# Cross-attention stack: row maxima subtracted on GpSimd and the exponential taken behind the turn in the last layer, scores in a pool of five PSUM banks

### What does this kernel compute?

```python
# layer 3 (the last), H=256, 32 query heads, 8 key heads, head size 8
q, k, v = hidden @ Wq + bq, encoder @ Wk + bk, encoder @ Wv + bv
scores = einsum('bkgld,bksd->bkgls', q, k) / sqrt(8) + mask   # 128 x 128 for each head
attn = softmax(scores, axis=-1)
out = einsum('bkgls,bksd->bkgld', attn, v).reshape(b, l, H) @ Wo + bo
x = out + hidden
return (x - mean(x)) * rsqrt(var(x) + 1e-6) * gamma + beta
# layer 0: 16 heads of 64, 256 keys; layer 1: 16 heads, 256 keys, an MLP of 1024 behind it
# layer 2: 16 heads, 128 keys, an MLP of 1024 behind it
```

### What does the change do?

In the last layer GpSimd adds the negated row maxima to the scaled scores, a half of 128 x 512 at a time (`shift`); TensorE turns the shifted scores, and ScalarE takes the exponential of a turned half in one instruction, out of PSUM, in place of the copy. The exponentials for each head are gone from that layer. In layers 1 to 3 the scores no longer have fixed banks: each half is an entry in the list of bank uses, and scores and all other products share five banks, given out by a list that is laid out anew. Work is put in a new order on TensorE, VectorE, ScalarE and GpSimd from the end of layer 0 on. The set of multiplications by values and ones, the scaling and the maxima stay what they were. The diff is cut to its core: the lists of calls are shown for ScalarE's and GpSimd's last layer only.

```diff
+BANKS = 5
+SHIFTED = 3
...
-        banks = (ps_w[:, 0, :], ps_w[:, 1, :], ps_s[:, 1, 0, :])
+        banks = (ps_w[:, 0, :], ps_w[:, 1, :], ps_s[:, 1, 0, :], ps_s[:, 0, 0, :], ps_s[:, 0, 1, :])
...
             def scores(layer, b, u):
 
-                n = number(layer, b, u)
-                if n > N0:
-
-                    pe.wait_ge(scaled_halves, 2 * (n - N0))
-                for mm in (scores1, scores2, scores3)[layer - 1](b, u):
-                    mm.then_inc(scores_halves, 1)
+                names = [f"s{layer}_{b}_{v}_{half}" for v in ((u, u + 1) if layer in PAIRED else (u,)) for half in range(2)]
+                dst = [begin(name) for name in names]
+                for name, mm in zip(names, (scores1, scores2, scores3)[layer - 1](b, u, dst)):
+                    end(name, mm)
...
                     if layer == 1:
                         pe.wait_ge(probs_halves, 2 * (n - N0) + 2)
+                    elif layer >= SHIFTED:
+                        pe.wait_ge(shifted_halves, 2 * (n - number(SHIFTED, 0, 0)) + half + 1)
                     else:
                         pe.wait_ge(exp_halves, 2 * (n - N0) + half + 1)
                     pe.wait_ge(pt_copied[half], n)
...
-            def scores3(b, g):
+            def scores3(b, g, dst):
                 copied(f"q3_{b}")
                 pe.wait_ge(k3_m_ready[b], 1)
                 pair, e = divmod(g, 2)
-                last = [None, None]
-                for half in range(2):
-                    own = quadrant(e * 2 + half)
-                    last[half] = pe.matmul(ps_s[:, 0, half, :], q_st[own, b, pair, :],
-                                           k_m3[own, b].rearrange("p h s -> p (h s)"), start=True, stop=True)
-                return last
+                own = [quadrant(e * 2 + i) for i in range(len(dst))]
+                return [pe.matmul(dst[i], q_st[own[i], b, pair, :], k_m3[own[i], b].rearrange("p h s -> p (h s)"),
+                                  start=True, stop=True) for i in range(len(dst))]
...
                 n = number(layer, b, u)
                 for half in halves:
-                    dve.wait_ge(scores_halves, 2 * (n - N0) + half + 1)
+                    name = f"s{layer}_{b}_{u}_{half}"
+                    src = ready(name)
                     pv = split_heads(layer, probs[:, n % 4, half * 512:(half + 1) * 512])
-                    nc.vector.scalar_tensor_tensor(pv, split_heads(layer, ps_s[:, 0, half, :]), SCALE3 if layer == 3 else 1.0,
-                                                   mask_of(layer, b).broadcast_to(list(pv.shape)), ALU.mult,
-                                                   ALU.add).then_inc(scaled_halves, 1)
+                    copied(name, nc.vector.scalar_tensor_tensor(pv, split_heads(layer, src), SCALE3 if layer == 3 else 1.0,
+                                                                mask_of(layer, b).broadcast_to(list(pv.shape)), ALU.mult,
+                                                                ALU.add))
 
             def row_max(layer, b, u, halves=(0, 1)):
                 n, heads = number(layer, b, u), 2 if layer == 1 else 4
                 for half in halves:
-                    dve.wait_ge(scaled_halves, 2 * (n - N0) + half + 1)
-                    nc.vector.tensor_reduce(negmax[:, n % 4, half * heads:(half + 1) * heads],
-                                            split_heads(layer, probs[:, n % 4, half * 512:(half + 1) * 512]), AX.X, ALU.max,
-                                            negate=True).then_inc(max_halves, 1)
+                    name = f"s{layer}_{b}_{u}_{half}"
+                    wait_copied(name)
+                    src = probs[:, n % 4, half * 512:(half + 1) * 512]
+                    nc.vector.tensor_reduce(negmax[:, n % 4, half * heads:(half + 1) * heads], split_heads(layer, src), AX.X,
...
                 for half in halves:
                     act.wait_ge(pt_ready[half], n + 1)
-                    nc.scalar.copy(pt[:, number(layer, b, u) % 2, half, :], ps_t[:, half, :]).then_inc(pt_copied[half], 1)
+                    if layer >= SHIFTED:
+                        ins = nc.scalar.activation(pt[:, n % 2, half, :], ps_t[:, half, :], ACT.Exp)
+                    else:
+                        ins = nc.scalar.copy(pt[:, n % 2, half, :], ps_t[:, half, :])
+                    ins.then_inc(pt_copied[half], 1)
...
             gelus(2, 1, 1)
-            exps(3, 0, 0, (0,))
-            exps(3, 0, 0, (1,))
-            exps(3, 0, 1, (0,))
-            exps(3, 0, 1, (1,))
+            copy_turned(3, 0, 0, (0,))
             copy_turned(3, 0, 0, (1,))
-            copy_turned(3, 0, 0, (0,))
-            exps(3, 0, 2, (0,))
-            exps(3, 0, 2, (1,))
-            copy_turned(3, 0, 1, (1,))
             copy_q3(1)
             copy_turned(3, 0, 1, (0,))
-            exps(3, 0, 3, (0,))
-            exps(3, 0, 3, (1,))
+            copy_turned(3, 0, 1, (1,))
             copy_turned(3, 0, 2, (1,))
-            exps(3, 1, 0, (0,))
             copy_turned(3, 0, 2, (0,))
-            exps(3, 1, 0, (1,))
             copy_turned(3, 0, 3, (1,))
             copy_turned(3, 0, 3, (0,))
-            exps(3, 1, 1, (0,))
-            exps(3, 1, 1, (1,))
             copy_turned(3, 1, 0, (1,))
             copy_turned(3, 1, 0, (0,))
-            exps(3, 1, 2, (0,))
             copy_turned(3, 1, 1, (1,))
             copy_turned(3, 1, 1, (0,))
-            exps(3, 1, 2, (1,))
-            exps(3, 1, 3, (0,))
             copy_turned(3, 1, 2, (0,))
+            load_table(ACT.Exp, 3)
             copy_turned(3, 1, 2, (1,))
-            exps(3, 1, 3, (1,))
             copy_turned(3, 1, 3, (0,))
             copy_turned(3, 1, 3, (1,))
 
...
+            def shift(layer, b, u, half):
+
+                n = number(layer, b, u)
+                pool.wait_ge(max_halves, 2 * (n - N0) + half + 1)
+                pv = probs[:, n % 4, half * 512:(half + 1) * 512].rearrange("p (h s) -> p h s", h=4)
+                top = negmax[:, n % 4, half * 4:(half + 1) * 4]
+                nc.gpsimd.tensor_tensor(pv, pv, top.unsqueeze(2).broadcast_to(list(pv.shape)),
+                                        ALU.add).then_inc(shifted_halves, 1)
 
...
+            residual3(0)
+            shift(3, 0, 0, 0)
+            shift(3, 0, 0, 1)
...
+            shift(3, 1, 3, 0)
+            shift(3, 1, 3, 1)
             residual3(1)
-            residual3(0)
```

More of the change, by code:

```diff
@@ L77 @@
                         ("gamma", FEAT), ("beta", FEAT)])
+BANKS = 5
+SHIFTED = 3
+PAIRED = ()
 def bank_uses(order):
-    count, out = [0, 0, 0], {}
+    count, out = [0] * BANKS, {}
     for name, bank in order:
@@ L267, in xattn_stack @@
         k0_hi_ready = sem("k0_hi_ready")
-        w_ready = [sem(f"w_ready{k}") for k in range(3)]
-        w_copied = [sem(f"w_copied{k}") for k in range(3)]
+        w_ready = [sem(f"w_ready{k}") for k in range(BANKS)]
+        w_copied = [sem(f"w_copied{k}") for k in range(BANKS)]
         scores_ready = sem("scores_ready")
@@ L673, in scores1 @@
                 copied(f"k1_{b}")
-                last = [None, None]
+                last = [None] * len(dst)
                 for e in range(2):
-                    for half in range(2):
-                        own = quadrant(part * 2 + half)
-                        last[half] = pe.matmul(ps_s[:, 0, half, e * KEYS1:(e + 1) * KEYS1], q_m[own, b, t, e, :],
-                                               ks[own, b, t, :], start=True, stop=True)
+                    for i in range(len(dst)):
+                        own = quadrant(part * 2 + i)
+                        last[i] = pe.matmul(dst[i][:, e * KEYS1:(e + 1) * KEYS1], q_m[own, b, t, e, :],
+                                            ks[own, b, t, :], start=True, stop=True)
                 return last
@@ L765, in q2, with scores2 @@
                 project(f"q2_{b}", lambda c, t: a2_w[:, 0, c, t * P:(t + 1) * P], FC, lambda c: lat_t[:, b, c, :], TOK)
-            def scores2(b, t):
+            def scores2(b, t, dst):
                 copied(f"q2_{b}")
                 pe.wait_ge(k_m2_ready[b], t + 1)
-                return [pe.matmul(ps_s[:, 0, half, :], qs[HALF[half], b, t, :],
+                return [pe.matmul(dst[half], qs[HALF[half], b, t, :],
                                   k_m2[HALF[half], b, t].rearrange("p h i -> p (h i)"), start=True, stop=True)
@@ L863, in _ @@
             out0(1, 2, 0)
+            pe.wait_ge(exp_done, N0)
             out0(6, 7, 0)
-            pe.wait_ge(exp_done, N0)
             turn0(TAIL + 2)
+            out0(2, 3, 0)
+            out0(3, 4, 0)
+            turn0(TAIL + 3)
             start_sum(1)
-            out0(2, 3, 0)
-            turn0(TAIL + 3)
-            out0(3, 4, 0)
             out0(0, 1, 1)
@@ L883, in _ @@
             q1(0)
-            q1(1)
             scores(1, 0, 0)
-            k1(1)
             scores(1, 0, 1)
             v1(0)
+            keys2()
+            pe.wait_ge(wm1_loaded, 16)
```

(171 more changed lines are left out.)

101 lines of the change are left out of this document (42 added, 59 removed), and 20 rows, old and new, of the table USES.

### What does the profiler show before the change?

How to read it: one execution, slowest core, us unless ns; L and a number is a source line. 1 busy time by engine, 2 the same in 40 slices (tenths; PEclk the granted TensorE clock), 3 DMA queues, 4 the chain that set the end, 5 groups by cost and what they waited for, 6 DMA issues and landing times.

```text
span 226.5 us, 5064 instructions; the slowest of 8 cores (224.0 to 226.5 us)
## 1 busy us (share of the span) xinstructions
PE 211.3 (93%) x1956; PEld 169.2 (75%) x1956; DVE 144.7 (64%) x292; ACT 153.0 (68%) x449; POOL 98.0 (43%) x97
## 2 busy tenths in 40 slices
PE   7888999999999999999999999999889999999960
PEld 3677989889897988897777878976558966556740
DVE  1185766646468762247998953449994408979873
ACT  3258999787875857514899964245995248999930
POOL 7056995958668146032557994511020200200011
PEclk9999999999999999999999999999999999999996
DMA  6684554655840000019910000000000000000000
GB/s 124 215 182 163 169 171 165 228 154 218 229 156 3 1 3 1 0 46 321 321 55 3 1 3 3 0 1 0 3 0 3 0 3 0 0 4 0 4 23 23
DMA packets 5975, 16.99 MB, mean 75 GB/s; under 512 B 832, under 2 KB 2880, under 8 KB 5312
## 3 DMA queue, kind: packets, MB, share of 16 engines
q1 hardware_dynamic: 5952, 16.68, 23.6%
HBM read 16.41 MB, written 0.26 MB: 74 GB/s over the span
## 4 chain that ended last, share of the span: by engine, by line
PE 63%; ACT 14%; DVE 9%; DMA 7%; POOL 3%; issue 2%; SPq 0%; POOLq 0%; DVEq 0%
ACT probs L1665 9%; DMA w_raw<-w_dram 7%; PE ps_w L442 7%; PE ps_w L730 7%; PE ps_t L529 6%; PE ps_t L540 6%; PE ps_w L485 5%; PE ps_w L739 5%; PE ps_s L507 4%; ACT pt L1673 4%; PE ps_w L562 3%; PE ps_t L625 3%; DVE probs L1200 3%; PE ps_s L812 2%; DVE negmax L1208 2%
## 5 line engine op out<-in xcount | busy, mean ns | idle before, releaser
L1665 ACT ACTIVATE probs<-probs,negmax 128x128 f32<-128x128 f32 (+1 forms) x128 | 46.3, 425 | 9.8 <-DVE negmax L1208 9.7
L1868 POOL TENSOR_TENSOR probs<-probs,rsum 128x1024 f32<-128x1024 f32 (+1 forms) x16 | 29.6, 1865 | 19.8 <-DVE rsum L1061 19.5
L1606 ACT ACTIVATE probs<-ps_s,negmax 128x256 f32<-128x256 f32 x64 | 29.8, 494 | 0.5 <-DVE negmax L1056 0.5
L1208 DVE TENSOR_REDUCE negmax<-probs 128x4 f32<-128x512 f32 (+1 forms) x40 | 26.6, 677 | 0.6 <-DVE q_m L1258 0.2
L625 PE MATMUL ps_t<-ident,probs 128*128 128x128 f32 x160 | 23.5, 280 | 2.0 <-ACT probs L1665 1.7
L1673 ACT COPY pt<-ps_t 128x512 f32<-128x512 f32 x40 | 22.2, 581 | 3.7 <-PE ps_t L625 3.7
L625 PEld LDWEIGHTS ps_t<-ident,probs 128*128 128x128 f32 x160 | 17.4, 140 | 9.1 <-ACT probs L1665 5.0
L1883 POOL TENSOR_SCALAR var_eps<-mv 128x1 f32<-128x1 f32 (+1 forms) x10 | 2.8, 279 | 44.1 <-DVE mv L1159 42.3
L1056 DVE TENSOR_REDUCE negmax<-ps_s 128x4 f32<-128x1024 f32 x15 | 17.8, 1216 | 4.2 <-PE ps_s L507 4.2
L1875 POOL TENSOR_TENSOR probs<-probs,rsum 128x512 f32<-128x512 f32 x16 | 16.4, 1040 | 9.1 <-DVE rsum L1236 9.1
L1704 ACT ACTIVATE gelu_t<-ps_w,col 128x128 f32<-128x128 f32 x32 | 9.2, 371 | 16.5 <-PE ps_w L730 16.4
(11 more groups left out here) (160 smaller groups left out, 526.7 us busy)
## 6 DMA issues: line engine op xcount, KB each, us to landing
m_w<-wm_dram SPq DMA_DIRECT2D x2, 2048.0 KB, 13.5
w_raw<-w_dram SPq DMA_DIRECT2D x7, 512.0 KB, 7.5
wv_raw<-w_dram SPq DMA_DIRECT2D x8, 256.0 KB, 4.3
a_w<-wa_dram SPq DMA_DIRECT2D x2, 1024.0 KB, 7.8
row<-rows_dram SPq DMA_DIRECT2D x1, 1376.0 KB, 8.1
a_w<-wa_dram SPq DMA_DIRECT2D x1, 704.0 KB, 9.2
w_raw<-w_dram SPq DMA_DIRECT2D x2, 256.0 KB, 4.9
wo<-wo_t_dram SPq DMA_DIRECT2D x1, 512.0 KB, 5.8
```

The costliest lines, as they stand in the source:

```text
L1208: nc.vector.tensor_reduce(negmax[:, n % 4, half * heads:(half + 1) * heads], split_heads(layer, probs[:, n % 4, half * 512:(half + 1) * 51 ...
L1606: ins = nc.scalar.activation(probs[:, slot, j * LEN:(j + 1) * LEN], ps_s[:, n % 2, h, it * LEN:(it + 1) * LEN], ACT.Exp, bias=negmax[:, sl ...
L1665: ins = nc.scalar.activation(part, part, ACT.Exp, bias=negmax[:, n % 4, j:j + 1], scale=1.0, accum_out=psum_row[:, n % 4, j:j + 1] if laye ...
L1868: nc.gpsimd.tensor_tensor(pv, pv, rsum[:, n % 4, first:4].unsqueeze(2).broadcast_to(list(pv.shape)), ALU.mult).then_inc(probs_ready, 1)
```

### How fast was the old version?

| | before |
|---|---|
| time, median of 3 runs | 228.22 us (228.16 to 247.82) |
| the profiled execution, its own time | 228.35 us |
| span of its slowest core (core 7) | 226.5 us |
| spans of the eight cores | 224.0 to 226.5 us |
| busy: PE, DVE, ACT, POOL | 211.3, 144.7, 153.0, 98.0 us |
| granted TensorE clock of the cores | 0.990 to 0.996 |
| chain that ended last, by engine | PE 63%, ACT 14%, DVE 9%, DMA 7%, POOL 3% |

### Faster or slower?

New time over old: 0.9863, so faster.

The changed kernel took 224.05 to 227.78 us in four runs (median 225.57 us); the ratio to the kernel before is 0.9863, 95% interval 0.9839 to 0.9888, that is 3.1 us less than 228.2 us. The ratio compares fast runs alone and so leaves out the 227.78 us, which is the profiled execution, and the two executions of the kernel before at 247.8 us; it is not the quotient of the medians over all runs.

What follows compares the result with a forecast made beforehand. ScalarE was taken to bound the last layer's attention, with VectorE and TensorE close behind once it is relieved. Terms of -2.7 us there and -0.5 us before it took 228.2 to 225.0 us, range 221.5 to 228.6 us.

Steps and rivals of the forecast that it cites:

- its term of 2.7 us: Last layer: the gain counted in the sum for taking the 64 single-head exponentials off ScalarE, -2.7 us.
- ScalarE bounds the last layer, and removing its exponentials gains 2 to 3 us: Last layer's attention, 187 to 218 us: ScalarE falls from 29 to about 9 us busy; gain 2 to 3 us.
- VectorE keeps its 27 us, so the stretch can shrink only to 28 or 29 us: Last layer's attention: VectorE's unchanged 27 us, with TensorE close behind, limits the shrinking from 31 to about 28 to 29 us.
- Five banks let TensorE run ahead: Last layer: TensorE runs scores ahead of VectorE, whose idle time before the scaling is 6.7 us; helps reach the bound.
- Order saves 0.5 us before the last layer: Layer 1, where ScalarE is busy all 18 us and keeps its exponentials: the new order saves perhaps 0.5 us.
- A projection waits for a bank whose scores are read late: Shared banks: two or three waits of about 1.4 us could halve the gain and end at about 229 us.

Runs made afterwards that it cites:

- the new head of layer 1 alone: Kernel before with only layer 1's head reordered: scores(1, 0, 0) ahead of q1(1), entry 1's work later on VectorE, spread_q1(0) first on GpSimd; ratio 1.0024.

### Why was the prediction right or wrong?

The time was forecast at 225.0 us, within 221.5 to 228.6 us. The measured ratio of 0.9863 makes it 225.1 us. That the sum came out is luck: the last layer gained 1.3 us more than its term of 2.7 us, by another mechanism than the one named, and losses on the slower cores, which were not in the sum, took about as much back.

**"ScalarE bounds the last layer, and removing its exponentials gains 2 to 3 us": this step failed.** ScalarE was busy 29 of 31 us, but that made it a second bound and not the only one. With the 64 exponentials removed in the kernel before and nothing else changed, the ratio was 1.0004 and the last layer went from 39.4 to 39.1 us, with the same waits of VectorE for scores, to 0.01 us. What set the pace there was the interplay of TensorE and VectorE: the order of their work, and the two fixed banks for scores. The **main cause of the measured gain** is that three things meet in the last layer: ScalarE is relieved, TensorE computes scores ahead into a pool of banks, and VectorE takes its work in a better order. The last layer fell from 39.4 to 35.3 us on all cores. The relief alone gains 0.3 us, order and banks without it 0.4 us, both together 4.0 us. With the exponentials for single heads back on ScalarE in the changed kernel the layer took 39.0 us; with all 16 row maxima on VectorE directly behind the scalings that they read, 37.3 us; with the scores in two banks again, 45.1 us or more, of which 1.7 us or more were lost to half clock. How much of it TensorE's order gives and how much the banks is open, as five banks were not run with the old order.

**"VectorE keeps its 27 us, so the stretch can shrink only to 28 or 29 us": too small.** From the first scaling to the last maximum VectorE took 27.2 us before and 23.7 us after. Of the 3.5 us, 2.4 us are waits for scores that are gone (6.6 us less the first wait of 4.2 us). The remaining 1.1 us fit the distance of a scaling from a maximum that reads it: 0.72 us directly behind, 0.60 us for instructions with another between them. Ten of the 16 maxima stood directly behind their scalings before, one does now, and nine times 0.12 us is 1.1 us. With all 16 directly behind their scalings the layer took 1.95 us more, which is 0.13 us for each of the 15 further pairs. In its place in the sum stood 2.7 us; measured were 4.0 us, of which 0.5 us lie behind the last maximum. The Trainium skill says in "VectorE: DVE Perf Modes", section "The DRAIN you can't avoid", that eight copies with a semaphore after each took as long as eight with one semaphore after the last, so that the semaphore cost nothing extra. No run here leaves a semaphore out. Here the instructions and their semaphores stayed, and the place of an instruction that waits for another's result still made 1.95 us.

**"Five banks let TensorE run ahead": right**, and worth more than was said, together with the new order: VectorE's waits for scores behind the first are gone, and the new order on two banks of scores was slower than the kernel before (ratio 1.0471).

**"Order saves 0.5 us before the last layer": about right on some cores, missing on the slowest ones.** The time is that of the slowest of eight cores. On a core that neither waited nor lost clock, layer 1's attention became 1.2 us shorter and its MLP 0.6 us longer; what shortens the attention, the rest of the order or the banks, is open, as the new head of layer 1 alone made it 0.5 us longer. But TensorE's wait for the MLP's weights now stands ahead of the third unit's scores. In the profiled execution it held TensorE for 2.5 us on core 0, 1.6 us on core 4, 1.0 us on core 2 and 0.6 us on core 6, and cores 0 and 4 fell to half clock, 1.2 GHz, for 3.4 us after it. These two causes account for each core: the attention of layer 1 took 33.0 us on the four cores without the wait, 33.7 and 34.1 us on cores 6 and 2, and 36.4 and 37.2 us on cores 4 and 0, where half clock cost another 1.7 us. The wait is not peculiar to that execution. In the traces of three kernels with the same layer 1 and only another last layer (exponentials for single heads back, scores in two banks, maxima directly behind their scalings) it stands on 5, 7 and 4 of eight cores and takes 0.2 to 2.4 us. With the wait at its first use no core waited there, yet three cores had a piece of half clock earlier, behind a gap of 0.9 us ahead of the first scores, and lost 1.7 us each; a gain in time was not shown. A core without wait or half clock gained 4.8 us (224.7 to 219.9 us); the kernel gained 3.1 us. The Trainium skill's page "TensorE: Matmul & The Clock Gate", section "What's actually happening", says that a monitor sets TensorE's clock by how busy it has been of late, at half or full rate; both levels and the order, idle first and half rate after, are what these traces show. That the idle time causes it here is argued from that order and is not shown, and the length of the wait does not decide it: in the traces with this layer 1 the clock fell behind waits of 1.6, 2.0, 2.2 and 2.5 us, and not behind those of 1.8, 1.9 and 2.4 us. The same gap of 0.9 us stands on all eight cores of the changed kernel, and none fell in the 8 us behind it, and in a run that had only the new head of layer 1 in the kernel before, TensorE had a gap of 0.8 us in the same place, and none of the eight cores fell ahead of the end. The kernel before had no such piece on any core either.

**"A projection waits for a bank whose scores are read late": did not come.** The wait that cost time was one for weights.

### What carries over to other kernels?

An engine that is busy 94% of a stretch is a suspect, not the culprit: look at what the engine that starves is waiting for. Here VectorE waited for scores of TensorE, and relief for ScalarE paid only once the others could run ahead; two changes that are worth 0.3 and 0.4 us alone were worth 4 us together. On a busy VectorE put another instruction between a producer and its reader. Put a wait for a transfer directly ahead of its first use, since the lateness of transfers differs from core to core (0 to 2.5 us here) and the slowest core counts; that it shortens the kernel was not shown here, only that the waits went.

### What did the runs show of the hardware that was not expected?

- A VectorE instruction of 128 x 512 that reads its forerunner's output started 0.72 us after it, one that doesn't 0.60 us after it.
- GpSimd's 128 x 512 addition with a broadcast operand took 1.04 us beside a VectorE that was nearly always busy, and VectorE's scalings took the same 0.68 us with GpSimd busy (18 us of the stretch) and idle (2.3 us).
- An exponential from PSUM took 0.60 us for 128 x 512; the same numbers as four instructions of 128 x 128 cost 1.2 us (8 in 2.45 us).
- TensorE's clock fell to half for 3.4 us on some cores and not on others of the same run, and eight products took 3.68 us in place of 1.99 us. It fell behind waits of 1.6, 2.0, 2.2 and 2.5 us and not behind others of 1.8, 1.9 and 2.4 us in the same place; behind a gap of 0.9 us it fell on three of eight cores in one run, on two in another and on none in two.
